# GATv2 layer pair on one core: segment maxima on 128 lanes, row scaling in place, and diagonal weights with ScalarE's lift in the second loop

## The chip, the cores and the metric

One core of a Trainium2 chip runs the whole program. Its engines run side by side, each with its own instruction stream: TensorE (PE, with PEld for its weight loads), VectorE (DVE), ScalarE (ACT), GpSimd (POOL) and the DMA queues of SyncE (SP) and POOL. They meet only at semaphores. The metric is the device time of one execution in microseconds (us); the kernel before takes 1198.49 us (median of three runs, 1198.48 to 1199.0).

## The reference

Everything is float32. There are 625 nodes with 768 features and 20,000 edges, sorted by destination (`dst`).

```
h = relu(layernorm(x))
for two layers (8 heads of 96, then 1 head of 768):
    fs = h @ Ws + bs ; fd = h @ Wd + bd                       # [625, 768] each
    e  = leaky_relu(fs[src] + fd[dst], 0.2)                   # per edge
    logits = sum over a head of e * attn
    m  = segment_max(logits, dst) ; ex = exp(logits - m[dst])
    alpha = ex / segment_sum(ex, dst)[dst]
    out = elu(segment_sum(alpha * fs[src], dst))
    layer 1: h = layer_norm(out + h) * w + b ; layer 2: h = layer_norm(out) * w + b
result = x + h
```

## The kernel before, in words

Edges of one destination are cut into groups of G = 4, a "quad". Each of the 128 lanes holds one quad, and QT = 43 tiles of 128 quads hold all of them. A tile of an edge loop is called a trip here.

Each layer has the same stages:

- **Projection.** TensorE transposes the five node chunks (`transposes`), ScalarE copies the transposes into SBUF (`copy_hT`), and `project(l, n)` makes ten table blocks (n = 0 to 4 for fs, 5 to 9 for fd), 24 matmul records each. VectorE (`table`) adds the bias and some columns, and SyncE stores each block in the DRAM tables. In layer 2 the first `transposes(1, 0)` waits until four chunks of `h` are final.
- **Edge loop.** POOL issues five indirect gathers a trip: four of fs rows (`sources`, two halves j = 0, 1 and j = 2, 3) into `gring`, a ring of three, and one of fd rows (`destinations`) into `fring`. Its waits: `destinations(t)` for the logits of trip t-2, the halves of `sources(t)` for the second and fourth sum of trip t-3. VectorE makes the logits. In layer 2 that is `pair(0)` (an add over two gathered rows), two `dot`s, `pair(1)`, two `dot`s, and `smallest`, which gives the quad's maximum one trip later. The fd row comes to VectorE through PSUM: `lift` (two matmuls with the identity, four records) copies it there, and it stands in TensorE's order between the second and third `add_edge` two trips earlier. ScalarE (`weigh`) makes the exponentials and multiplies the gathered rows in place, in layer 2 four rows of 776 columns a trip; `add_edge` sums the four weighted rows with the identity as weights into PSUM; ScalarE (`save`) puts the sum into `vres`. In layer 1 POOL multiplies the fourth row (`weigh3`).
- **Segment stage** (`segments`). The quads' maxima are to become maxima over a node. TensorE transposes `gmax` to 43 lanes with, in layer 1, 8 x 128 = 1024 columns. VectorE scans forward and backward with `brk`, which holds -1e30 where a new node begins; the edges of each row are carried over lanes by two more transposes, two scans on 8 lanes (1 in layer 2) and a last transpose; then 2 x 8 `scalar_tensor_tensor` put what was carried back into the rows. The difference goes through ScalarE's exp, TensorE transposes it back, and VectorE copies it to `wq`. The constants are made inside the stage. The last trip's four sums are issued between these steps.
- **Items.** 47 pairs (tile, chunk) are summed into the nodes by one-hot matmuls (`item`, 8 records each, `hots` made by VectorE in `hot`). In layer 1 VectorE and ScalarE also scale the rows of `vres` by `wq`. In layer 2 the weight is put into the one-hot instead, and for that `pick` first spreads `wq` over the items (16 small instructions on VectorE).
- **Nodes** (`nodes`): division, ELU, layer norm, in three groups of chunks.

The order on every engine is the order written out in the program; the loops of the middle trips are real loops on TensorE, ScalarE and VectorE (three trips a turn) and are unrolled on POOL. The lines that matter: `pair` L945, `dot` L998, `smallest` L1003, `lift` L1318, `add_edge` L1308, `weigh` L601 and L609, `save` L616 and L617, gathers L517 and L522, scans L1041 and L1043, carrying back L1069, `transposes` L1204, `project` L1217, `item` L1353 and L1356.

Of the kernel before, what the change touches and what calls it, by code (L numbers as in the profile page):

```python
# [18 lines left out]
def gnn_kernel(nc, x, src, dst, W1s, b1s, W1d, b1d, attn1, ln1_w, ln1_b,  # L19
# [26 lines left out]
    ITEMS = QT + NC - 1  # L46

# [8 lines left out]
    with ctx:  # L56
# [13 lines left out]
        gmax = sb("gmax", [P, QT, H1])  # L70
        mask = sb("mask", [P, QT, G])
        srcq = sb("srcq", [P, QT, G], i32)
        dstrow = sb("dstrow", [P, QT], i32)
        dstq = sb("dstq", [P, QT])
# [7 lines left out]
        picked = sb("picked", [P, QT])  # L82
        wsel = sb("wsel", [P, ITEMS])
# [14 lines left out]
        dstT = sb("dstT", [QT, P])  # L98
# [98 lines left out]
        iota_lo = cz([P])  # L197
        srcf = cz([QT, G])


        def combine_views(H):
            cg = Carve(gflat[:, G * ROW:2 * G * ROW])
            v = {}
            v["brk"] = cg([H * P + 1])
            v["fwd"] = cg([H, P])
            v["outer"] = cg([2, P])
            v["change"] = cg([P + 1])
            v["edgeq"] = cg([2, H])
            v["edge"] = cg([2, H])
            v["dqe"] = cg([QT, 2])  # L210
            v["link"] = cg([2 * QT + 1])
            v["val"] = cg([QT, 2])
            v["sf"] = cg([QT, 2])
            v["sm"] = cg([QT, 2])
            v["back"] = cg([2, H])
            cg = Carve(gflat[:, 2 * G * ROW:])
            v["mT"] = cg([H, P])
            v["seg"] = cg([H, P])
            v["zrow"] = cg([512], bf16)
            v["w"] = wq[:, :, 0:H]  # L220
            v["iota"] = gflat[:, HOTS + 4 * D:HOTS + 4 * D + P]
            return v
# [3 lines left out]
        assert HOTS + 4 * D + P <= RING * G * ROW  # L226
# [43 lines left out]
        e0_ready = sem("e0_ready")  # L270
        dst_mm = sem("dst_mm")
# [54 lines left out]
        ORDER = ((0, 1, 3, 2), (0, 1, 2, 3))  # L326
        ROWS = [((0, P),)] * (NC - 1) + [((0, NLAST - 1), (NLAST - 1, NLAST))]
# [47 lines left out]
        def _(sp):  # L375
# [51 lines left out]
            for l in range(2):  # L427
# [6 lines left out]
                sp.wait_ge(dlt_ready[l], QT)  # L434
                sp.dma_start(lnw, params[l][5].partition_broadcast(P)).then_inc(ln_in, 16)
# [26 lines left out]
        def _(po):  # L462
# [78 lines left out]
            def weigh3(t):  # L541

                po.wait_ge(exp_done[0], t + 1)
                row = gring[:, t % RING, G - 1, 0:D].rearrange("p (h d) -> p h d", h=H1)
# [3 lines left out]
            for l in range(2):  # L548
# [29 lines left out]
        def _(act):  # L578
# [56 lines left out]
            for l in range(2):  # L635
# [47 lines left out]
                if l == 0:  # L683
                    for c in range(1, NC):
                        copy_hT(1, c)
# [769 lines left out]
```

## Time and profile before

| | us |
|---|---|
| median of the runs | 1198.49 |
| the profiled execution | 1199.67 |
| its span | 1197.5 |
| first edge loop, first pair add to last logits | 125.5 to 563.6 |
| first segment stage, to the first item | 563.6 to 587.8 |
| second edge loop, first fd row landed to last dots | 762.2 to 1095.9 |
| second segment stage, to the first item | 1096.1 to 1110.7 |

Of the span TensorE is busy 86%, VectorE 82%, POOL 55%, ScalarE 49%. A busy share is an average over stages with different limits; what a change in a stage is worth is read from the waits in that stage. Times in the rows are from the start of the span.

### The profile page before, as it was taken

The numbers are of one execution on the slowest core, as the hardware profiler recorded it, in microseconds if no ns is written. First come the engines' busy times: TensorE is split into PE (matmuls) and PEld (weight loads), VectorE is DVE, ScalarE is ACT, GpSimd is POOL, SyncE is SP. The second block draws the span as 40 slices with busy tenths as digits, with TensorE's granted clock in tenths as the row PEclk, the third lists the DMA queues.
The fourth block names the chain that finished last, engine by engine and source line by source line (L and its number), as shares of the span: only waits on it lengthen the run. The fifth ranks groups of instructions, "written<-read, shape, count | busy, mean of one in ns | idle before, by whom it ended". The sixth has DMA issues, their size and how long they took to land.

```text
span 1197.5 us, 14932 instructions
## 1 busy us (share of the span) xinstructions
PE 1026.0 (86%) x4289; PEld 669.2 (56%) x4289; DVE 982.6 (82%) x1475; ACT 585.1 (49%) x1611; POOL 655.3 (55%) x543
## 2 busy tenths in 40 slices
PE   5997588888888888888699899398999899998895
PEld 4654455555565555555488565144444444444785
DVE  6773799999999999999786744589999999997635
ACT  2000377777777777777533200056666555555012
POOL 1276488888878888885000002257777677772000
PEclk9999699999999999999799899789999999999898
DMA  7213477677767777763102314368888788885001
GB/s 272 107 56 121 146 203 199 197 199 198 199 176 200 198 198 197 197 199 114 77 2 79 119 52 149 120 187 262 265 265 264 254 266 264 264 259 192 2 27 39
DMA packets 46669, 203.16 MB, mean 170 GB/s; under 512 B 9190, under 2 KB 9816, under 8 KB 46376
## 3 DMA queue, kind: packets, MB, share of 16 engines
q0 software_dynamic: 35776, 170.96, 47.7%
q1 hardware_dynamic: 10856, 31.73, 7.1%
q8 instruction: 20, 0.33, 0.1%
q14 instruction: 17, 0.14, 0.0%
HBM read 190.43 MB, written 12.23 MB: 169 GB/s over the span
## 4 chain that ended last, share of the span: by engine, by line
PE 41%; DVE 31%; issue 18%; ACT 5%; DMA 3%; POOL 2%; DVEq 1%; ACTq 0%; SPq 0%; POOLq 0%
PE ps L1217 14%; DVE z L945 13%; PE ps L1308 10%; PE ps L1353 10%; DVE z L993 7%; PE ps L1318 5%; ACT gring L609 3%; DVE lgt L963 1%; DMA gring<-fs_table,srcq 1%; POOL gring L517 1%; DVE lgt L967 1%; ACT dlt L605 1%; PE ps L1356 1%; DVE gmax L970 1%; DMA fring<-fd_table,dstrow 1%
## 5 line engine op out<-in xcount | busy, mean ns | idle before, releaser
L517 POOL DMA_INDIRECT gring<-fs_table,srcq x344 | 431.6, 1255 | 294.7 <-DMA fs_table<-vres 152.8
L1308 PE MATMUL ps<-gring,ident 128*128 128x388 f32 x1376 | 503.2, 505 | 87.5 <-POOL gring L545 36.7
L1308 PEld LDWEIGHTS ps<-gring,ident 128*128 128x128 f32 x1376 | 250.7, 192 | 298.9 <-POOL gring L545 61.6
L601 ACT ACTIVATE gring<-gring 128x96 f32<-128x96 f32 x1032 | 278.8, 360 | 1.4
L945 DVE TENSOR_TENSOR z<-gring,ps 128x1540 f32<-128x1540 f32 x86 | 151.1, 1757 | 31.0 <-PE ps L1318 31.0
L945 DVE TENSOR_TENSOR z<-gring,fring 128x1552 f32<-128x1552 f32 x86 | 153.5, 1785 | 17.5 <-DMA fring<-fd_table,dstrow 12.2
L998 DVE SCALAR_TENSOR_TENSOR z<-z,a 128x770 f32<-128x770 f32 x172 | 158.5, 959 | 1.5
L993 DVE SCALAR_TENSOR_TENSOR z<-z,a 128x1536 f32<-128x1536 f32 x86 | 152.4, 1772 | 2.9
L1353 PE MATMUL ps<-vres,gring 128*128 x564 | 147.9, 403 | 6.7 <-DVE gring L1090 3.7
L609 ACT ACTIVATE gring<-gring,dlt 128x776 f32<-128x776 f32 x172 | 147.9, 930 | 1.4
L522 POOL DMA_INDIRECT fring<-fd_table,dstrow x86 | 109.8, 1277 | 69.4 <-DMA fd_table<-vres 29.0
L1294 PE MATMUL ps<-z,ident 128*128 128x128 f32 x860 | 118.2, 285 | 0.0
L1353 PEld LDWEIGHTS ps<-vres,gring 128*128 128x128 f32 x564 | 103.1, 196 | 19.1 <-issue 8.4
L1294 PEld LDWEIGHTS ps<-z,ident 128*128 128x128 f32 x860 | 104.0, 194 | 0.0
L1217 PE MATMUL ps<-gring,vres 128*128 128x384 f32 x240 | 85.6, 518 | 2.8 <-issue 1.8
L1318 PE MATMUL ps<-fring,ident 128*128 128x512 f32 (+1 forms) x172 | 66.7, 512 | 16.7 <-DMA fring<-fd_table,dstrow 9.3
L1217 PE MATMUL ps<-vres 128*128 128x384 f32 x240 | 77.7, 485 | 0.0
L959 DVE TENSOR_REDUCE redu<-z 128x16 f32<-128x1536 f32 x43 | 75.4, 1753 | 1.5
L605 ACT ACTIVATE dlt<-neglog,gmax 128x4 f32<-128x4 f32 x43 | 13.0, 301 | 129.6 <-DVE gmax L1003 129.6
L513 POOL DMA_INDIRECT srcq<-src_win,gmax x43 | 41.8, 971 | 58.1 <-DVE gmax L889 45.3
L545 POOL TENSOR_TENSOR gring<-gring 128x768 f32<-128x768 f32 x43 | 65.8, 1530 | 9.8 <-ACT gring L596 9.1
L1217 PEld LDWEIGHTS ps<-gring,vres 128*128 128x128 f32 x240 | 48.1, 204 | 36.4 <-issue 8.2
(242 smaller groups left out, 815.6 us busy)
## 6 DMA issues: line engine op xcount, KB each, us to landing
gring<-fs_table,srcq POOLq DMA_INDIRECT x344, 4.7
fs_table<-vres SPq DMA_DIRECT2D x10, 388.0 KB, 2.3
fd_table<-vres SPq DMA_DIRECT2D x10, 388.0 KB, 3.0
gring<-in_L_gnn_W1s_dram SPq DMA_DIRECT2D x1, 2304.0 KB, 10.1
vres<-in_L_gnn_W1d_dram SPq DMA_DIRECT2D x1, 2304.0 KB, 18.2
gring<-in_L_gnn_Wos_dram SPq DMA_DIRECT2D x1, 2304.0 KB, 8.4
vres<-in_L_gnn_Wod_dram SPq DMA_DIRECT2D x1, 2304.0 KB, 10.4
h_saved<-vres SPq DMA_DIRECT2D x1, 1920.0 KB, 8.8
```

Of the source, the lines that this page charges most:

```text
L517: po.indirect_dma_start(gring[:, u, j, :], None, fs_table[l], bass.IndirectOffsetOnAxis(ap=srcq[:, t, j:j + 1], axis=0))\
L522: po.indirect_dma_start(fring[:, u, :], None, fd_table[l], bass.IndirectOffsetOnAxis(ap=dstrow[:, t:t + 1], axis=0))\
L601: last = nc.scalar.activation(part, part, ACT.Copy, scale=gring[:, u, j, D + h:D + h + 1])
L609: nc.scalar.activation(gring[:, u, j, :], gring[:, u, j, :], ACT.Copy, scale=dlt[:, u, j, 0:1]).then_inc(prod_ready[l], 1)
L945: return mark(tt(z[:, two, 0:wide], gring[:, u, two, 0:wide], bc(fd, 1, 2), ALU.add))
L993: return nc.vector.scalar_tensor_tensor(two, two, 0.0, bc(a08[:, 0:D], 1, 2), ALU.max, ALU.mult)
L998: return nc.vector.scalar_tensor_tensor(row, row, 0.0, a08[:, :], ALU.max, ALU.mult, accum_out=neglog[:, u, j:j + 1])
L1217: last = mm(ps[:, b + hf, 0:D // 2], hT[:, k, c * P:(c + 1) * P], (ws, wd[l])[m][:, k, hf * (D // 2):(hf + 1) * (D // 2)], start=(k == 0), ...
L1294: last = mm(to, ident[:, :], parts[:, f, :, :], start=False, stop=(f == FOLD - 1), skip_group_check=True)
L1308: last = mm(ps[:, 2 * u + hf, 0:HALF], ident[:, :], gring[:, u, j, hf * HALF:(hf + 1) * HALF], start=(at == 0), stop=(at == G - 1), skip_g ...
L1318: last = mm(psf[:, 3072 + a:3072 + b], ident[:, :], fring[:, u, a:b], start=True, stop=True)
L1353: mm(psf[:, ds(C * D + k * third, third)], hots[:, i, :], row[:, k * third:(k + 1) * third], start=False, stop=False, skip_group_check=True)
```

## The change

- **Segment stage of layer 1** works on 128 lanes = 16 tiles x 8 heads, in NB = 3 blocks of 128 columns, so 384 columns instead of 1024. Edges are moved across lanes by two matmuls with `in_head` and `head_of`. The carried maxima become start values of a second pair of scans per block (`carried`) in place of the 16 `scalar_tensor_tensor`. The weights come back with three transposes. Layer 2 stays on 43 lanes, with `carried` for one block.
- **Prepared constants.** `brk0`, `brk1`, `link`, `in_tile`, `in_head`, `head_of` and the transposed destinations are made before the first edge loop (`segment_constants`, between tables 7 and 8, plus copies and six more TensorE instructions near tables 1 to 3).
- **Last trip.** In layer 1 POOL multiplies two of the four rows of the last trip, ScalarE two with the save of trip 41 between them, and the sums run in the order 3, 2, 0, 1; the last `save` moves behind the exp.
- **Rows scaled in place** in layer 2: VectorE multiplies each row of `vres` by its weight before that item's one-hot; `pick` for the weights is gone.
- **Diagonal weights** in the second loop: ScalarE makes `diags` = identity times the exponential (128 x 128, four a trip) instead of scaling 776 columns, and `add_edge` uses it as weights over the untouched gathered row. `diags` lies in `lnwb`, so SyncE's load of the layer norm constants waits for the last sum.
- **ScalarE's lift:** one activation of 770 columns to PSUM per trip in place of TensorE's four records, one trip ahead, before `save(t-2)` and `weigh(t)`.
- **Between the layers** `transposes(1, 0)` no longer waits for four chunks, `transposes(1, 1)` comes ahead of `project(1, 0)`, and ScalarE copies both before the last chunk's ELU.

```diff
-                if l:
-                    te.wait_ge(h_ready[1], NC - 1)
                     transposes(l, 0)
+                    te.wait_ge(mean_ready, NC - 2)
+                    transposes(l, 1)
+                    te.wait_ge(mean_ready, NC - 1)
...
-                        nc.scalar.activation(gring[:, u, j, :], gring[:, u, j, :], ACT.Copy,
+                        nc.scalar.activation(diags[:, u, j, :], ident[:, :], ACT.Copy,
                                              scale=dlt[:, u, j, 0:1]).then_inc(prod_ready[l], 1)
+            def lift(t, u, trip):
+                act.wait_ge(rows_in_a[1][u], (trip + 1) * 48)
+                if not isinstance(t, int) or t:
+                    act.wait_ge(loop_step[1], t * PER[1] - 2)
+                nc.scalar.activation(psf[:, 3072:3072 + D + 2], fring[:, u, 0:D + 2], ACT.Copy).then_inc(fd_up, 1)
...
+                    with act.Fori(1, LOOPS) as i:
+                        for u in range(RING):
+                            lift(i * RING + (u + 1), (u + 1) % RING, i + 1 if u == RING - 1 else i)
+                            save(1, i * RING + (u - 2), (u - 2) % RING)
+                            weigh(1, i * RING + u, u)
...
+            def carried(to, runs, of, back, n):
+                step.note(nc.vector.tensor_copy(to[0][:, n * P:n * P + 1], back[:, n, 0:1]))
+                step(nc.vector.tensor_tensor_scan(to[0][:, n * P + 1:(n + 1) * P], runs[:, n * P + 1:(n + 1) * P],
+                                                  of[:, n * P + 1:(n + 1) * P], back[:, n, 0:1], ALU.add, ALU.max))
+                step.note(nc.vector.tensor_copy(to[1][:, (n + 1) * P - 1:(n + 1) * P], back[:, n, 1:2]))
+                return step.note(nc.vector.tensor_tensor_scan(to[1][:, n * P:(n + 1) * P - 1][:, ::-1], ...
...
-                for k in range(2):
-                    for h in range(H):
-                        got = step.note(nc.vector.scalar_tensor_tensor(seg, cb["outer"][0:T, k, :], cb["back"][0:T, k, h:h + 1],
-                                                                       seg, ALU.add, ALU.max))
+                for n in range(blocks):
+                    got = carried((fwd, seg), runs, mx, back, n)
...
-                if l:
-                    pick(wsel, cb["w"].rearrange("p t h -> p (t h)"), 0.0)
...
+                if l and i < QT:
+                    ts(vres[:, i, :], vres[:, i, :], w_of(1)[:, i:i + 1], None, ALU.mult)
+                ts(hots[:, i, :], iota[:, :], rel[:, i:i + 1], None, ALU.is_equal).then_inc(hot_ready[l], 1)
...
+                by = diags[:, u, j, :] if l else ident[:, :]
-                    last = mm(ps[:, 2 * u + hf, 0:HALF], ident[:, :], gring[:, u, j, hf * HALF:(hf + 1) * HALF],
+                    last = mm(ps[:, 2 * u + hf, 0:HALF], by, gring[:, u, j, hf * HALF:(hf + 1) * HALF],
...
-                if above is not None:
-                    lift(t + 2, (u + 2) % RING, above)
```

## Rows read from the trace of the kernel before

**Rows 1.** Windows: stretch, its us; PE, PEld, DVE, ACT, POOL busy (instructions), PEclk, DMA, GB/s
```profile
793.00:1089.00 296.00, 266.10 (x783) 144.15 (x782) 279.80 (x430) 175.38 (x273) 215.17 (x194) 1.00 0.82 262
...
572.00:574.00 2.00, 2.00 (x6) 1.12 (x5) 1.38 (x7) 0.00 (x0) 0.00 (x0) 0.71 0.92 387
```
**Rows 2.** Groups by form, second loop: line engine op shapes xcount | busy us, mean ns
```profile
L1308 PE MATMUL ps<-gring,ident 128*128 128x388 f32 x594 | 209.6, 495 | 26.5 <-ACT gring L609 26.5
...
L998 DVE SCALAR_TENSOR_TENSOR z<-z,a 128x770 f32<-128x770 f32 x148 | 136.4, 959 | 1.3
L945 DVE TENSOR_TENSOR z<-gring,ps 128x1540 f32<-128x1540 f32 x75 | 131.8, 1757 | 13.5 <-PE ps L1318 13.5
L609 ACT ACTIVATE gring<-gring,dlt 128x776 f32<-128x776 f32 x149 | 128.2, 930 | 1.2
```
**Rows 3.** Timeline of a trip, second loop: start, us, instruction [idle before <-releaser]
```profile
853.89 1.76 DVE L945 TENSOR_TENSOR z<-gring,ps 128x1540 f32<-128x1540 f32 x1 [0.29 <-PE ps L1318]
...
859.89 1.46 PE L1318 MATMUL ps<-fring,ident 128*128 128x512 f32 x4
...
860.13 0.96 DVE L998 SCALAR_TENSOR_TENSOR z<-z,a 128x770 f32<-128x770 f32 x1
...
861.38 1.76 DVE L945 TENSOR_TENSOR z<-gring,ps 128x1540 f32<-128x1540 f32 x1 [0.29 <-PE ps L1318]
```
**Rows 4.** POOL: its fs gathers in the first and second loop, and its timeline
```profile
L517 POOL DMA_INDIRECT gring<-fs_table,srcq x164 | 235.4, 1435 | 54.3 <-issue 45.5 <-PE ps L1308 8.8
...
L517 POOL DMA_INDIRECT gring<-fs_table,srcq x143 | 158.0, 1105 | 61.7 <-issue 35.0 <-PE ps L1308 26.7
...
933.22 0.95 POOL L517 DMA_INDIRECT gring<-fs_table,srcq  x1 [2.11 <-issue]
...
946.03 0.95 POOL L517 DMA_INDIRECT gring<-fs_table,srcq  x1 [0.30 <-issue]
```
**Rows 5.** Chain and timeline from the second loop's start, and its last trip
```profile
762.33 2.92 PE ps L1318 x4
...
785.66 1.76 DVE L945 TENSOR_TENSOR z<-gring,ps 128x1540 f32<-128x1540 f32 x1 [4.62 <-PE ps L1318]
...
793.06 1.76 DVE L945 TENSOR_TENSOR z<-gring,ps 128x1540 f32<-128x1540 f32 x1 [0.19 <-PE ps L1318]
...
1088.68 1.76 DVE L945 TENSOR_TENSOR z<-gring,ps 128x1540 f32<-128x1540 f32 x1 [0.44 <-PE ps L1318]
```
**Rows 6.** Timeline of the first segment stage, and a scan of the second
```profile
566.97 2.28 DVE L1041 TENSOR_TENSOR_SCAN gring<-gring,ps 43x1024 f32<-43x1024 f32 x1
...
572.06 4.57 PE L1308 MATMUL ps<-gring,ident 128*128 128x388 f32 x8
...
577.05 4.40 DVE L1069 SCALAR_TENSOR_TENSOR gring<-gring 43x128 f32<-43x128 f32 x16
...
587.75 2.92 PE L1353 MATMUL ps<-vres,gring 128*128 x6 [1.02 <-DVE gring L1088]
...
1098.49 0.41 DVE L1041 TENSOR_TENSOR_SCAN gring<-gring,ps 43x128 f32<-43x128 f32 x1
```
**Rows 7.** Timeline between the layers
```profile
669.17 2.82 PE L1204 MATMUL ps<-ident,gring 128*128 128x128 f32 x12 [5.86 <-DVE gring L1164]
...
684.51 0.55 DVE L753 TENSOR_TENSOR vres<-ps,vres 128x384 f32<-128x384 f32 x1
...
690.32 7.91 PE L1217 MATMUL ps<-gring,vres 128*128 128x384 f32 x24
```
**Rows 8.** Timeline after the second loop, and a two-operation scaling of a row
```profile
1096.52 0.18 DVE L1185 TENSOR_SCALAR gmax<-gmax 128x43 f32<-128x43 f32 x1 [0.45 <-ACT dlt L605]
...
1110.68 2.92 PE L1353 MATMUL ps<-vres,gring 128*128 x6 [3.66 <-DVE gring L1090]
...
1117.64 1.54 PE L1353 MATMUL ps<-vres,gring 128*128 x6
...
L1162 DVE TENSOR_SCALAR gring<-gring,mv,rstd 128x768 f32<-128x768 f32 x4 | 2.7, 679 | 0.1
```

More of the change, by code:

```diff
@@ L597, in weigh @@
                     act.wait_ge(exp_done[l], t + 1)
-                    for j in range(G - 1):
+                    for j in range(G - 2 if tail else G - 1):
+                        if tail and j == 1:
+                            save(0, t - 1, (t - 1) % RING)
                         for h in range(H1):
@@ L683, in _ @@
                 if l == 0:
[L684 removed]
+                    for c in range(2, NC):
                         copy_hT(1, c)
@@ L1277, in _ @@
             project(0, 2)
-            te.wait_ge(e0_ready, 1)
-            nc.tensor.transpose(ps[0:QT, 3, 0:P], dstq[:, :], ident[:, :]).then_inc(dst_mm, 1)
+            te.wait_ge(dq_ready, 1)
+            nc.tensor.transpose(ps[0:QT, 3, 0:P], dstq[:, 0:QT], ident[:, :])
+            for b in range(NB):
+                nc.tensor.transpose(ps[:, 3, (1 + b) * P:(2 + b) * P],
+                                    dq8[:, b * TB:(b + 1) * TB, :].rearrange("p t h -> p (t h)"), ident[:, :])
+            for k in range(2):
+                last = mm(ps[0:H1, 2, k * NB * TB:(k + 1) * NB * TB], ends[:, k, :], dstq[:, :], start=True, stop=True)
+            last.then_inc(dst_mm, 1)
             project(0, 3)
@@ new lines, in _ @@
+                if l == 0:
+                    last = mm(ps[0:H1, 3, 0:2 * NB * TB], in_head[:, :], cb["edge"].rearrange("p t k -> p (t k)"),
+                              start=True, stop=True)
+                else:
+                    for k in range(2):
+                        last = nc.tensor.transpose(ps[0:1, 3, k * QT:(k + 1) * QT], cb["edge"][0:QT, 0, k:k + 1],
+                                                   ident[0:QT, 0:QT])
+                last.then_inc(seg_mm, 1)
+                add_edge(l, QT - 1, 0, (0, 2)[l])
@@ new lines, in _ @@
+                te.wait_ge(seg_in, 2 * l + 2)
+                if l == 0:
+                    last = mm(ps[:, 2, 0:2 * NB * TB], head_of[0:H1, :], cb["sm"][0:H1, :], start=True, stop=True)
+                else:
+                    for k in range(2):
+                        last = nc.tensor.transpose(ps[0:QT, 2, k:k + 1], cb["sm"][0:1, k:2 * QT:2], ident[0:1, 0:1])
+                last.then_inc(seg_mm, 1)
+                for at in ((1, 2, 3), (3,))[l]:
+                    add_edge(l, QT - 1, 0, at)
```

352 lines of the change are left out of this document (190 added, 162 removed).

## The prediction

> **What bounds the kernel now.** I read the windows first, then the groups of the second loop by form, the timeline of one trip, POOL's timeline, and the timelines of the stretches between the loops. The time is a sum of stages with different limits, and the change touches four of them.
>
> In the second loop VectorE is busy 279.8 of 296 us, TensorE 266.1, at a granted clock of 1.00 [rows 1]. A trip takes 7.49 us, from 853.89 to 861.38, and each first add is preceded by 0.29 us idle that the lift on TensorE ends [rows 3]. So VectorE's work is 7.20 us a trip, and TensorE is late by 0.29 because the lift (1.46 us) stands in its order among the sums. POOL is close behind: it issues five gathers a trip, and where it ran without a wait for TensorE, ten gathers began within 12.81 us (933.22 to 946.03, nine steps of 1.42), which is 7.12 us for five [rows 4].
>
> At the loop's start the third pair add waits 4.62 us [rows 5]: its lift is queued behind sums that wait for the weights. In the first segment stage VectorE does a scan of 1024 columns (2.28 us, twice) and 16 carrying instructions (4.40 us), and the first item starts at 587.75 [rows 6]. Between the layers TensorE waits 5.86 us for the fourth chunk's `h` [rows 7]. After the second loop 14.2 us pass from 1096.52 to the first item [rows 8].
>
> **The change part by part.** The sum is made against the profiled execution, 1199.67 us (span 1197.5).
>
> *Prepared constants.* About 15 VectorE instructions of at most 384 columns, together some 3 us by the 0.41 us of a 128-column scan and its like [rows 6], and six small TensorE instructions. The hiding work is the stream of 43 index gathers on POOL, for which VectorE then waits and which does not start later, since it is released before any of these. I take 0. If that cover were gone: 3 to 4 us.
>
> *First segment stage.* From two scans of the same kind, 43x128 in 0.41 and 43x1024 in 2.28, a column costs 2.09 ns over 0.14 [rows 6]; 384 columns cost 0.95. From the logits of the last trip (563.6) the last sums of trip 41 hold TensorE to about 564.6, three transposes to 565.1, two scans to 567.0, the edges to 567.3, matmul and two small scans to 568.3. TensorE meanwhile does edge 3 (four records, at 0.35 each: 209.6 us over 594 records [rows 2], at the high clock, 2.4 GHz) and then `head_of`, to 569.2. Reduce 0.6, six scans of 127 columns with their copies 3 x 1.05 = 3.2, the difference 0.5: 573.5. Exp about 0.6 (776 columns take 0.93, rows 2), transposes 0.4, copy 0.5: weights at 575.0. The last three sums end at 573.5 at the high clock, and the last save, behind the exp, at 574.9. Before, the first item came 2 us after the weights; so it comes at 577.0, 10.7 earlier. But TensorE idles some 2.4 us before edge 3. After an idle of about 2 us in this same stage the granted clock fell (0.71 in 572 to 574) and eight records took 4.57 [rows 1, 6] instead of eight times 0.35. If that comes again, edge 3 is 0.9 later, and the last sums and the save end at 577.9: gain 7.9. I take 9.5; ends 7.5 and 13 (the upper if the first items, 2.92 for six records against 1.54 later [rows 6, 8], also run warm). The two POOL multiplications are done by 567 and delay nothing.
>
> *Between the layers.* The items end at 663.3 (669.17 less 5.86 [rows 7]); chunks 0 and 1 are long final, so both transposes are done at 664.9 and ScalarE's first copy at 665.1, while chunks 2 and 3 have been read out of the PSUM banks; the first weights were loaded from item 36 on. The first projection then runs 665.1 to 672.9, beside VectorE's work on chunks 3 and 4. The third projection (690.32 before, rows 7) needs VectorE's read of the first table's second half (684.51, rows 7, end 685.06). That follows chunk 4's ELU, which loses the wait for one ScalarE copy and gets two earlier ones: 1.0 sooner. So the third projection starts at 684.05, 6.2 earlier, and from there all ten are TensorE's and keep the lead. Ends 4 and 7.
>
> *Start of the second loop.* The first lift took 2.92 on TensorE at the low clock [rows 5]; on ScalarE 770 columns are priced by the 0.93 of 776 [rows 2]. The second and third lift wait only for the pair before, not for sums. The first add is thus 2.2 earlier, the third could be at 777.4 in place of 785.66. Then the gathers of trip 3 decide, which need the sums of trip 0: these still start cold, about 774.2, two edges in 5.5; issue 2.3 and landing near 4.7 give 786.6, with the lift 787.5 against 793.06 [rows 5]. Gain 5.6; ends 3.5 and 8.3 (sums warm).
>
> *Second loop.* From 793.06 to 1088.68 are 39 trips, 295.6 us, 7.58 each [rows 5]; TensorE loses four records of lift (1.46). Its four edges stay eight matmuls of 388 columns, two records each (495 ns mean duration, overlapping [rows 2]), now with a new weight matrix where the identity was loaded anew for every record anyway: I add nothing. ScalarE exchanges four activations of 776 columns (0.93) for four of 128 and one of 770; it has slack. Its order: lift(t+1) waits for VectorE's second pair of t and ends about 1.0 later, when two dots still run (2 x 0.96); so the add finds it done. VectorE's own 7.20 remains. It can be 7.12, since the accumulator read at the end of a dot runs beside the next instruction, and about 0.35 comes once per three trips for the loop's turn, now hidden in the 0.29: 7.24 on average. 39 x 7.24 = 282.4, and 3 us for stalls like POOL's 2.11 [rows 4]: 285.3, gain 10.3. Ends 2 (POOL or the transfers hold it at 7.5) and 15. For the waits: behind ScalarE's lift(t+1) stand save(t-2), whose sums are done by then, and weigh(t), whose logits come 3.6 us later; the weights for TensorE are ready sooner, since a diagonal is shorter than a row. The sums release POOL's two halves 1.9 us sooner relative to VectorE.
>
> *After the second loop.* `pick` goes (16 dependent instructions from the weights to the first one-hot), its place is taken by one row scaling, at most the 0.68 of two operations on 768 columns [rows 8]. Counting from the last maximum (1096.52 less 0.45, 1096.07 [rows 8]): negation +0.6, trip 41's sums end +0.8, transpose +1.1, two edges +3.8, back and forth with `carried` to +7.2, exp and transpose +7.9, weights +8.2, save +8.5, item +9.6, against +14.6 [rows 8]. Gain 5.0; ends 3.5 and 7.5 (first items warm). Per item VectorE then needs about 0.95 and TensorE 1.5 [rows 8], so VectorE stays ahead. The later loads of the layer norm constants have 40 us of items over them.
>
> Sum: 9.5 + 6.2 + 5.6 + 10.3 + 5.0 = 36.6, so 1163.1 for an execution like the profiled one, and 1162 against the median, which is 1.2 lower. All low ends together: 20.5; all high ends: 51.
>
> **A rule of the skill, weighed.** POOL's issue of a gather takes 0.95 at its shortest, 1.105 on average in the second loop and 1.435 in the first [rows 4]; in the second loop those that are longer begin while a `dot` runs. The Trainium skill, GPSIMD Engine Reference, section Specifications, says that GpSimd's SBUF interfaces are shared with VectorE and contend with instructions in a 2-port mode or with two SBUF inputs. The rows agree in direction (first loop: adds and weighings with two SBUF inputs; second: only the dots). By that rule a denser VectorE stretches POOL; its price is the second rival.
>
> **The rivals.**
> 1. *POOL or the transfers become the bound of the second loop.* For: 7.12 for five gathers is hardly under 7.24, and DMA is busy 0.82 already [rows 1, 4]. Against: TensorE frees the ring sooner, so POOL no longer waits 0.7 a trip. At 7.5 a trip the loop gains 2 instead of 10.3: 1170. Chance 0.22.
> 2. *Slower: POOL's issues stretch as in the first loop.* Five of 1.435 + 0.30 make 8.7 us a trip, 39 x (8.7 - 7.58) = 44 lost in place of 10.3 won, 26 won elsewhere: 1216. It decides from 8.25 a trip on, a mean of 1.35 per issue. Against: the dots' share of a trip only rises from 3.8 in 7.49 to 3.8 in 7.24. Chance 0.04.
> 3. *TensorE's clock falls in the second loop*, since its idle per trip grows from 0.7 to about 1.6 in one piece. For: the fall in rows 1 and 6. Against: a late TensorE has no idle left and recovers. Eight records in 5.5 instead of 2.9 make a trip's sums 11.1; lateness of 2.7 meets a slack of about 2.4 at the gathers. A microsecond each third trip costs 13: 1175. Chance 0.10.
> 4. *The edits cancel:* VectorE gains in one place are waits in the next, as where the lift is hidden but the gathers land no earlier, and the segment stage goes by the sums at the low clock. All low ends: 1178. Chance 0.06.
> Forecast: 0.58, with its own range 1155 to 1169.
>
> **Numbers.** No change can't be told from 0.2%, 2.4 us. Faster: all but rival 2 and a remainder for a mechanism not seen, 0.93; same 0.02; slower 0.05. The range 1153 to 1176 takes in the forecast and rivals 1 and 3.
>
> **What would show it.** Right: pair adds 7.12 to 7.2 apart with 7.5 each third, without idle ended by the lift; the third add about 777, the fourth 787; `transposes(1, 0)` right behind the last item and the third projection 6 us nearer to it; first item 13 to 16 us after the first loop's last logits instead of 24; 10 us after the second's last maximum. Wrong: idle of the pair add ended by a gather in most trips (rival 1); mean issues of 1.3 and more (2); PEclk under 0.9 in the second loop (3); ScalarE's lift ending an add's wait, if the activation into PSUM takes over 1.8 us.

## The result and the profile after

| | before | after |
|---|---|---|
| median, us | 1198.49 | 1157.49 (four executions, 1154.3 to 1160.5) |
| profiled execution, its span | 1199.67, 1197.5 | 1154.31, 1152.5 |

The ratio is 0.966 with a 95% interval of 0.9632 to 0.9689. The profiled execution of after is the fastest of its four, 3.2 us under their median; where the 45.0 us between the two spans went is therefore not quite where the 41.0 us between the medians went. By stage, from the two timelines (gain positive; the last logits are taken at the start of the subtraction behind the last maximum, 563.38 and 565.14, and an item or a projection at its first matmul):

| stretch | before | after | gain |
|---|---|---|---|
| start to the first pair add | 125.54 | 127.32 | -1.8 |
| to the last logits of the first loop | 437.84 | 437.82 | 0.0 |
| to the first item | 24.37 | 14.90 | 9.5 |
| first to last item of layer 1 | 73.89 | 71.16 | 2.7 |
| last item to third projection | 28.68 | 22.61 | 6.1 |
| to the last `fd` row landed | 71.87 | 73.88 | -2.0 |
| to the fourth first add of loop 2 | 30.87 | 22.72 | 8.2 |
| 39 trips | 295.62 | 279.09 | 16.5 |
| to the last maximum's end | 7.39 | 7.39 | 0.0 |
| to the first item of layer 2 | 14.61 | 9.54 | 5.1 |
| from there to the end | 86.8 | 86.1 | 0.7 |

The second loop of after by windows and by form (the columns are those of [rows 1] and [rows 2]). TensorE's share has sunk from 90% to 76%, VectorE is busy 279.4 of 282 us, and its pair add, which sat idle 13.5 us for TensorE's lift [rows 2], now sits idle 1.7:
```profile
771.00:1053.00 282.00, 214.51 (x627) 115.85 (x627) 279.35 (x434) 126.11 (x319) 217.49 (x195) 1.00 0.86 276
```
```profile
L1372 PE MATMUL ps<-gring,lnwb 128*128 128x388 f32 x627 | 215.1, 496 | 67.5 <-ACT lnwb L620 67.5
L528 POOL DMA_INDIRECT gring<-fs_table,srcq x156 | 179.8, 1153 | 48.3 <-issue 47.7 <-PE ps L1372 0.6
L1059 DVE SCALAR_TENSOR_TENSOR z<-z,a 128x770 f32<-128x770 f32 x158 | 145.6, 959 | 1.3
L1006 DVE TENSOR_TENSOR z<-gring,ps 128x1540 f32<-128x1540 f32 x79 | 138.5, 1753 | 1.7 <-ACT ps L628 1.4
```
A trip of after, to be held against [rows 3]. The lift ends at 856.65, while the last dot runs and 0.26 us before the next first add, and first adds follow each other by 7.11 us, 856.91 to 864.02, with no idle:
```profile
855.83 0.82 ACT L628 ACTIVATE ps<-fring 128x770 f32<-128x770 f32 x1 [2.48 <-DMA gring<-fs_table,srcq]
...
856.91 1.75 DVE L1006 TENSOR_TENSOR z<-gring,ps 128x1540 f32<-128x1540 f32 x1
...
862.71 0.82 ACT L628 ACTIVATE ps<-fring 128x770 f32<-128x770 f32 x1 [2.24 <-DMA gring<-fs_table,srcq]
...
864.02 1.75 DVE L1006 TENSOR_TENSOR z<-gring,ps 128x1540 f32<-128x1540 f32 x1
```
The loop's start, which answers to [rows 5]. The third add no longer waits for a lift behind sums; the fourth, at 770.41, waits 0.36 for a lift that a gather held:
```profile
747.69 0.82 ACT L628 ACTIVATE ps<-fring 128x770 f32<-128x770 f32 x1 [62.73 <-DMA fring<-fd_table,dstrow]
...
754.88 1.28 ACT L616 ACT_TABLE_LOAD   x1
...
758.48 12.66 PE L1372 MATMUL ps<-gring,lnwb 128*128 128x388 f32 x32 [20.19 <-ACT lnwb L620]
...
763.60 0.94 POOL L528 DMA_INDIRECT gring<-fs_table,srcq  x1 [4.28 <-PE ps L1372]
...
769.56 0.82 ACT L628 ACTIVATE ps<-fring 128x770 f32<-128x770 f32 x1 [3.23 <-DMA gring<-fs_table,srcq]
...
770.41 1.76 DVE L1006 TENSOR_TENSOR z<-gring,ps 128x1540 f32<-128x1540 f32 x1 [0.36 <-ACT ps L628]
```
The first segment stage, which answers to [rows 6]. TensorE sits idle 3.01 us, VectorE 1.17 us for the matmul that stands behind an edge, and the items run warm, at 1.55 us each, from the first one on. (Warm and cold are used below for TensorE's two levels: a granted clock of 1.00, 2.4 GHz, and of 0.50, 1.2 GHz.)
```profile
566.91 0.95 DVE L1103 TENSOR_TENSOR_SCAN gring<-brk,ps 128x384 f32<-128x384 f32 x1 [1.58 <-PE ps L1444]
...
569.81 0.32 PE L1456 MATMUL ps<-gring,in_head 128*8 128x96 f32 x2 [3.01 <-DVE gring L1108]
...
571.96 4.18 PE L1372 MATMUL ps<-gring,ident 128*128 128x388 f32 x12
...
572.06 0.26 DVE L1125 TENSOR_TENSOR gring<-ps,in_tile 128x96 f32<-128x96 f32 x1 [1.17 <-PE ps L1466]
...
577.53 0.52 DVE L1135 COPY wq<-ps 128x344 f32<-128x344 f32 x1 [1.16 <-PE ps L1485]
...
580.04 1.55 PE L1405 MATMUL ps<-vres,gring 128*128 x6 [0.94 <-DVE gring L1145]
```
Between the layers [rows 7] and after the second loop [rows 8]. The transposes follow the last item at once; the third projection is 6 us nearer to it, but takes 9.65 in place of 7.91:
```profile
652.72 1.51 PE L1259 MATMUL ps<-ident,gring 128*128 128x128 f32 x12
...
654.57 7.98 PE L1272 MATMUL ps<-gring,vres 128*128 128x384 f32 x24 [0.34 <-ACT vres L597]
...
673.81 9.65 PE L1272 MATMUL ps<-gring,vres 128*128 128x384 f32 x24 [2.21 <-DVE vres L792]
...
1056.73 0.16 DVE L1068 TENSOR_REDUCE gmax<-neglog 128x1 f32<-128x4 f32 x1
...
1065.39 0.62 DVE L1144 TENSOR_SCALAR vres<-vres,wq 128x776 f32<-128x776 f32 x1
...
1066.43 2.92 PE L1405 MATMUL ps<-vres,gring 128*128 x6
```

### The profile page after: what moved, and what is told of

It is laid out like the page before. It is cut to its first block, busy times and chain, and to the rows that moved or that the text cites. A ratio compares the mean times of both kernels' runs of the same rounds, so it can differ in the third digit from the quotient of the medians.

```text
span 1152.5 us, 14595 instructions
## 1 busy us (share of the span) xinstructions
PE 958.4 (83%) x4110; PEld 633.0 (55%) x4110; DVE 989.4 (86%) x1487; ACT 525.8 (46%) x1646; POOL 657.7 (57%) x542
## 4 chain that ended last, share of the span: by engine, by line
DVE 30%; PE 28%; issue 19%; POOL 18%; DMA 2%; ACT 2%; DVEq 1%; SPq 0%; ACTq 0%; POOLq 0%
POOL gring L528 15%; DVE z L1006 13%; PE ps L1272 13%; PE ps L1405 10%; DVE z L1054 7%; POOL fring L533 3%; PE ps L1372 2%; DVE lgt L1024 1%; DVE lgt L1028 1%; DMA gring<-fs_table,srcq 1%; PE ps L1408 1%; DMA fring<-fd_table,dstrow 1%; DVE gmax L1031 1%; DVE stats L742 1%; DVE z L1059 0%
## 5 line engine op out<-in xcount | busy, mean ns | idle before, releaser
L528 POOL DMA_INDIRECT gring<-fs_table,srcq x344 | 439.6, 1278 | 253.2 <-DMA fs_table<-vres 135.9
L1372 PE MATMUL ps<-gring,lnwb 128*128 128x388 f32 x688 | 237.8, 499 | 87.7 <-ACT lnwb L620 87.7
L1372 PE MATMUL ps<-gring,ident 128*128 128x388 f32 x688 | 256.1, 507 | 52.5 <-POOL gring L556 36.7
L1372 PEld LDWEIGHTS ps<-gring,lnwb 128*128 128x128 f32 x688 | 128.1, 191 | 195.7 <-ACT lnwb L620 85.4
L1372 PEld LDWEIGHTS ps<-gring,ident 128*128 128x128 f32 x688 | 121.9, 192 | 163.1 <-POOL gring L556 61.5
L1405 PE MATMUL ps<-vres,gring 128*128 x564 | 144.5, 396 | 3.0 <-POOLq L583 1.0
L533 POOL DMA_INDIRECT fring<-fd_table,dstrow x86 | 104.9, 1220 | 66.3 <-DMA fd_table<-vres 29.0
L628 ACT ACTIVATE ps<-fring 128x770 f32<-128x770 f32 x43 | 35.1, 817 | 169.4 <-DMA gring<-fs_table,srcq 93.6
L1405 PEld LDWEIGHTS ps<-vres,gring 128*128 128x128 f32 x564 | 100.9, 192 | 14.2 <-issue 4.3
L1272 PEld LDWEIGHTS ps<-gring,vres 128*128 128x128 f32 x240 | 48.0, 203 | 38.6 <-issue 10.3
```

What stands on the lines that cost most here:

```text
L528: po.indirect_dma_start(gring[:, u, j, :], None, fs_table[l], bass.IndirectOffsetOnAxis(ap=srcq[:, t, j:j + 1], axis=0))\
L533: po.indirect_dma_start(fring[:, u, :], None, fd_table[l], bass.IndirectOffsetOnAxis(ap=dstrow[:, t:t + 1], axis=0))\
L1272: last = mm(ps[:, b + hf, 0:D // 2], hT[:, k, c * P:(c + 1) * P], (ws, wd[l])[m][:, k, hf * (D // 2):(hf + 1) * (D // 2)], start=(k == 0), ...
L1372: last = mm(ps[:, 2 * u + hf, 0:HALF], by, gring[:, u, j, hf * HALF:(hf + 1) * HALF], start=(at == 0), stop=(at == G - 1), skip_group_chec ...
L1405: mm(psf[:, ds(C * D + k * third, third)], hots[:, i, :], row[:, k * third:(k + 1) * third], start=False, stop=False, skip_group_check=True)
```

## The experiments

"Changed kernel" is the kernel after. A trip's time below is the first add of trip 42 less that of trip 3, over 39. The twelve runs came in three sets of four, each set on a chip of its own, with the kernel before beside them (medians 1197.8, 1199.1, 1199.5).

### The lift back on TensorE (e1)
```diff
-                            lift(i * RING + (u + 1), (u + 1) % RING, i + 1 if u == RING - 1 else i)   # ScalarE
...
                 add_edge(l, t, u, 1)
+                if above is not None:
+                    lift(t + 2, (u + 2) % RING, above)   # TensorE: two matmuls
```


> The changed kernel with the lift put back on TensorE (two matmuls per trip among the sums, two lifts ahead of the loop); the diagonals and everything else stay. Theory A (the loop's gain is the lift's: VectorE no longer waits for TensorE): the trips from the fourth add on go from 7.16 us back to 7.45 to 7.6, each first add is again preceded by about 0.3 us idle that the lift ends, and the start of the loop (last fd rows landed to fourth add) grows from 22.7 by 5 to 8 us; in all 1157.5 + 12 to 17 + 5 to 8, that is 1174 to 1183. Theory B (the diagonals free the ring sooner, and that paces the loop): the trips stay at 7.2 or less and only the start is lost, 1162 to 1166.

Measured: 1178.05 us, ratio 0.9828 (0.9811 to 0.9846), 20.6 above the changed kernel. A trip took 7.53, and the idle of the pair add is back (the third number, 15.1 us before 73 adds, where it was 1.7 before 79):
```profile
L996 DVE TENSOR_TENSOR z<-gring,ps 128x1540 f32<-128x1540 f32 x73 | 128.1, 1755 | 15.1 <-PE ps L1372 14.7
```
From the landing of the `fd` rows to the fourth add it lost 7.2 (5.1 behind the first add, 2.1 in the first lift itself), in the 39 trips 14.4. Theory A. So the lift is half of the whole change.

### The diagonals undone (e2)
```diff
-                        nc.scalar.activation(diags[:, u, j, :], ident[:, :], ACT.Copy,
+                        nc.scalar.activation(gring[:, u, j, :], gring[:, u, j, :], ACT.Copy,
```


> The changed kernel with the diagonals undone: in the second loop ScalarE again scales the four gathered rows of a trip (776 columns each) and TensorE sums them through the identity; ScalarE's lift and all else stay. Theory A (VectorE paces the loop, TensorE and ScalarE have slack): ScalarE grows by 4 x 0.5 us a trip to about 6 of 7.16, the sums end 0.5 to 1 us later, nothing is late for it, and the time stays within 4 us of 1157.5. Theory B (the diagonals are a part of the gain, through ScalarE's queue, where the lift then stands behind four rows of 0.93, or through the ring that is freed sooner): the trips grow by 0.1 to 0.3 us, 1161 to 1170, with idle of the pair add ended by the lift or the gathers.

Measured: 1158.50 us, ratio 0.967 (0.9656 to 0.9685); a trip 7.14. ScalarE's four activations of a trip take 3.4 us where the diagonals take 1.3, and nothing is late for it:
```profile
L1006 DVE TENSOR_TENSOR z<-gring,ps 128x1540 f32<-128x1540 f32 x75 | 131.5, 1754 | 1.0 <-ACT ps L628 0.9
L620 ACT ACTIVATE gring<-gring,dlt 128x776 f32<-128x776 f32 x150 | 129.1, 930 | 1.2
```
Theory A: the diagonals bring nothing that can be told here.

### The lift alone in the kernel before (e7)
```diff
+                    lift(t + 1, (t + 1) % RING, (t + 1) // RING)   # ScalarE, psf <- fring
+                    save(1, t - 2, t - 2)
+                    weigh(1, t, t)
```


> The kernel before with one part of the change only: the second loop's lift is an activation of ScalarE (in the order lift(t+1), save(t-2), weigh(t)); rows are scaled by ScalarE as before, and the segment stages, the transition and the constants are the old ones. Theory A (lift and loop stand alone, nothing of it leans on the other parts): trips of 7.58 become 7.12 to 7.2 and the loop's start loses 5 to 8 us; 1197.8 less 20.5 (what putting the lift back has cost) is 1177, with 1175 to 1180. Theory B (the gain needs the other parts, the earlier release of the ring or the diagonals): trips stay above 7.3, 1183 and more.

Measured: 1177.71 us, ratio 0.9834 (0.9799 to 0.9869), 21.4 under the kernel before of its set. A trip took 7.22 on average (281.6 us over the 39), a little above theory A's 7.12 to 7.2: 30 of them took 7.11 or 7.12, and the rest lies in a few long ones. The single part, put in alone or taken out alone, is worth the same 21 us: theory A, the lift leans on no other part.

### Less work for VectorE (e3), for POOL (e4), and for both (e12)
Three kernels that leave work out, to see what would hold a trip if VectorE did not:
```diff
-                row = z[:, j, 0:D + 2]           # one dot less: its row has 2 columns
+                n = D + 2 if j else 2
+                row = z[:, j, 0:n]
...
-                    destinations(l, t, u)        # one gather less, in layer 2
                     if l == 0:
+                        destinations(l, t, u)
```


> The changed kernel, where in the second loop one of the four dots of a trip covers 2 columns in place of 770 (the first logit is then wrong; that part of the computation is left out). It takes about 0.8 us of VectorE's work from each trip and nothing from POOL, TensorE or the transfers. Theory A (VectorE alone paces the loop at 7.16, POOL merely keeps up): a trip falls to 6.3 to 6.5 us, and the kernel by 28 to 35 us to some 1125. Theory B (POOL's five gathers, 7.0 to 7.1 us, are as long as VectorE's work): the trip stays at 7.0 to 7.15, the kernel at 1151 to 1157, and the pair add waits for gathers. Between them if POOL's issues get shorter when VectorE is less busy: 6.7.

> The changed kernel, where in the second loop from the fourth trip on the destination rows are not gathered again (the rows of the first three trips are used over and over; the logits are then wrong). It takes one of five gathers of a trip from POOL and a fifth of the bytes from the transfers, and leaves VectorE's instructions as they are. Theory A (VectorE paces): a trip stays at 7.1 to 7.16, the kernel within 3 us of 1157. Theory B (POOL or the transfers pace the trip or stretch VectorE's instructions): a trip falls below 7.0, the kernel below 1151.

> The changed kernel where in the second loop one dot of four covers 2 columns and the destination rows are not gathered again from the fourth trip on (both parts of the computation are left out). With one dot less alone a trip took 6.76 us, with one gather less alone 7.11. Theory A (at 6.76 it was POOL's five gathers or the transfers that held the trip): a trip now falls to VectorE's own work, 7.11 less 0.80, 6.3 us, and the kernel to 1121 to 1125. Theory B (something else, TensorE or ScalarE's order of work, held it at 6.76): the trip stays at 6.7 to 6.8, the kernel at 1138 to 1140.

Measured: one dot less 1139.82 us (1139.2 and 1140.4), a trip 6.76; one gather less 1156.19 (1155.2 and 1157.1), a trip 7.11; both less 1133.6 and 1139.5, a trip 6.66. The groups of POOL's source gathers and of the pair add, first with one dot less:
```profile
L528 POOL DMA_INDIRECT gring<-fs_table,srcq x157 | 159.7, 1017 | 50.7 <-issue 48.2 <-PE ps L1373 2.5
L1006 DVE TENSOR_TENSOR z<-gring,ps 128x1540 f32<-128x1540 f32 x79 | 138.7, 1755 | 17.8 <-ACT ps L628 17.5
```
with one gather less:
```profile
L528 POOL DMA_INDIRECT gring<-fs_table,srcq x153 | 178.3, 1165 | 92.7 <-PE ps L1372 56.3 <-issue 36.4
...
L1006 DVE TENSOR_TENSOR z<-gring,ps 128x1540 f32<-128x1540 f32 x76 | 133.2, 1753 | 0.7 <-ACT ps L628 0.7
```
with both less:
```profile
L528 POOL DMA_INDIRECT gring<-fs_table,srcq x155 | 160.5, 1035 | 97.0 <-PE ps L1373 59.8 <-issue 37.2
L1006 DVE TENSOR_TENSOR z<-gring,ps 128x1540 f32<-128x1540 f32 x78 | 137.0, 1756 | 13.8 <-ACT ps L628 13.4 <-DMA gring<-fs_table,srcq 0.2
```
In the changed kernel POOL issues without a pause (of its 48.3 us idle ahead of source gathers TensorE ends 0.6) and looks like a second bound. It is not: without one gather a trip is only 0.04 shorter, at 7.11, theory A of e4. Without one dot it is 0.40 shorter and not 0.80, the case that e3 puts between its theories: POOL issues back to back and its issues are shorter, 1.017 us instead of 1.153. That alone looks as if POOL's five gathers held it. But with the gather gone too it was to be 6.3 by theory A of e12 and was 6.66, just under the 6.7 to 6.8 of theory B: taking a gather from POOL gave 0.10 and no more. POOL then waits again for TensorE's sums (59.8 us), and the lift for the gathers; the chain through the ring of three slots (sums, gather, landing, lift, add, dots, weights) is the likely holder, which no run took apart. So VectorE's own work, 7.11, is the first limit; the next lies near 6.7, and what it is stays open.

### The old transition between the layers (e5)
```diff
-                        copy_hT(1, 1)                # ScalarE, before the last chunk's ELU
...
+                    te.wait_ge(h_ready[1], NC - 1)
                     transposes(l, 0)
-                    te.wait_ge(mean_ready, NC - 2)
-                    transposes(l, 1)
-                    te.wait_ge(mean_ready, NC - 1)
```


> The changed kernel with the transition between the layers put back: TensorE waits for the fourth chunk's h before it transposes the first, and ScalarE copies the second chunk's transpose after the last chunk's ELU. Theory A (as forecast: VectorE's chain through chunk 4 loses a wait and two copies, and the third projection follows it): from the last item to the third projection the 21.1 us become 26 to 27.5, and the kernel comes to 1157.5 + 5 to 6.5, that is 1162 to 1164. Theory B (only the first two projections move, the third waits for VectorE's tables anyway, whose own work is as long): 1 to 2.5 us, 1158.5 to 1160.

Measured: 1160.12 us (1156.5 to 1163.0), ratio 0.9667 (0.9632 to 0.9701), which by itself can't be told from the changed kernel. The trace is sharper: from the last item to the third projection 28.09 in place of 22.61 (5.5), but to the first add of the second loop 101.45 in place of 97.44, only 4.0. The third projection took 7.91 there:
```profile
684.38 7.91 PE L1271 MATMUL ps<-gring,vres 128*128 128x384 f32 x24
```
Neither theory: the lead is as large as A says, and a quarter or more of it is given back, because in the changed kernel TensorE stands idle 2.2 us in front of the third projection and runs its start at the lower clock (9.65 us). The filled kernel (e8) confirms it: with that idle filled the third projection takes 7.98.

### The weights picked into the one-hots (e6)
```diff
-                    ts(vres[:, i, :], vres[:, i, :], w_of(1)[:, i:i + 1], None, ALU.mult)
+                    ts(hots[:, i, :], iota[:, :], rel[:, i:i + 1], wsel[:, i:i + 1], ALU.is_equal, ALU.mult)
```


> The changed kernel where the second layer's weights go into the one-hots again: 16 dependent instructions of VectorE between the weights and the first item (picking the weight of each item), and no scaling of the summed rows by VectorE. Theory A (the items wait for that chain, and VectorE's 0.9 us per item is hidden under TensorE's 1.54): from the last maximum to the first item 9.5 becomes 12.3 to 13, the kernel 1160 to 1161.5. Theory B (the scaling, 43 x 0.6 us, holds back the items by as much as the pick did): within 1 us of 1157.5.

Measured: 1161.46 us (1158.3 to 1165.7), ratio 0.970 (0.9665 to 0.9734). From the last maximum to the first item 12.34 in place of 9.54, and from the first to the last item it took 72.7, as in the changed kernel (72.8):
```profile
1057.98 0.16 DVE L1068 TENSOR_REDUCE gmax<-neglog 128x1 f32<-128x4 f32 x1
...
1070.48 2.92 PE L1409 MATMUL ps<-vres,gring 128*128 x6 [2.85 <-DVE gring L1146]
```
Theory A in the trace: 2.8 of the 5.1 us of this stage are the pick.

### The changed kernel again (e9), and where its spread comes from


> The changed kernel as it is, a second time, beside the three others of this set on the same chip. If its spread (1154.3 to 1160.5 in four executions) comes from stretches of low granted clock behind idles of TensorE, its executions spread over some 5 us again, around 1157, and the profile's last logits to first item of the first segment stage lies between 14.7 and 17.6 us, longest where the windows of the stage show 0.5.

Measured: 1156.71 us (1154.9 to 1159.1), ratio 0.964 (0.9623 to 0.9658). Its profile (the slowest of the five) shows the same 3.0 us idle as above, but then the granted clock was at 0.51, that is at 1.2 GHz: the edge took 2.95 us where it took 1.57, VectorE waited 2.63 where it waited 1.17, and the first items were cold again. The timeline, and one window of 2 us:
```profile
569.96 0.46 PE L1456 MATMUL ps<-gring,in_head 128*8 128x96 f32 x2 [3.01 <-DVE gring L1108]
...
570.35 2.95 PE L1372 MATMUL ps<-gring,ident 128*128 128x388 f32 x4
...
573.81 0.26 DVE L1125 TENSOR_TENSOR gring<-ps,in_tile 128x96 f32<-128x96 f32 x1 [2.63 <-PE ps L1466]
...
581.79 2.92 PE L1405 MATMUL ps<-vres,gring 128*128 x6 [0.48 <-DVE gring L1145]
```
```profile
570.00:572.00 2.00, 2.00 (x5) 1.08 (x6) 0.69 (x2) 0.88 (x4) 0.00 (x0) 0.51 1.03 367
```
Nine profiles have this stage in the same form (the changed kernel twice, and seven variants that differ elsewhere). From the last logits to the first item it took 14.90 in two of them, 16.4 to 16.5 in five, and 17.6 in two. To the last item it took 86.1 in the first profile of the changed kernel and 90.3 in the second: one and the same program is 4.2 us apart by this stage and its first items alone, and its first four executions spread over 6.2. The expectation held: the five spread over 4.2 around 1156.7, with 16.5 us in the stage and the clock at its lower level there.

### The idles filled (e8)
```diff
+                    for _ in range(18):      # first segment stage; 14 ahead of the third projection
+                        nc.tensor.transpose(ps[:, 6, 0:P], ident[:, :], ident[:, :])
+                    for _ in range(28):      # ahead of the second loop
+                        mm(ps[:, 4, 0:3 * P].rearrange("p (a n) -> p a n", a=3), ident[:, :], bc(ident[:, :], 1, 3),
+                           start=True, stop=True)
```


> The changed kernel with idle of TensorE filled by work whose result nobody reads: 18 transposes of the identity (2.5 us at the high clock) in the 3.0 us idle of the first segment stage, 14 of them (1.9 us) in the 2.2 us idle ahead of the third projection of the second layer, and 28 matmuls of 384 columns (18.5 us) in the 20 us ahead of the second loop. Theory A (the granted clock falls after these idles, and that costs 0 to 2.7 us in the first segment stage, 1.7 in the third projection and about 1 at the loop's start): the third projection takes 7.9 to 8.0 in place of 9.65, the first segment stage takes 14.7 to 15 us from the last logits to the first item in every execution, and the median comes to 1153 to 1155. Theory B (the clock goes its way whatever fills the gaps, or what is late there meets a wait anyway): within 1.5 us of 1157.5; if the filling is itself late, up to 1160.

Measured: 1150.79 us (1149.4 to 1152.4, six executions), ratio 0.960 (0.9575 to 0.9625). The third projection takes 7.98, behind 0.71 us idle, and the window in which the first sums of the loop run reads 1.00, where the same window of the changed kernel reads 0.50:
```profile
674.32 7.98 PE L1272 MATMUL ps<-gring,vres 128*128 128x384 f32 x24 [0.71 <-DVE vres L792]
```
```profile
758.00:760.00 2.00, 2.00 (x8) 1.19 (x7) 2.00 (x3) 0.39 (x2) 0.49 (x1) 1.00 0.40 93
```
The fourth add comes without a wait, the segment stage took 14.82, and the six executions lie within 3 us. Theory A holds at the third projection and at the loop's start. In the first segment stage one profile can't tell, since two of the nine unfilled ones took 14.90. The median came lower than theory A's 1153. It is the fastest kernel here that leaves nothing out: 0.960 of the kernel before, where the changed kernel has 0.966 and, in the third set, 0.964; the medians are 5.9 to 6.7 apart, but on different chips. And not all of it need be the filling: of the 4.1 us between the two profiled spans (1152.5, 1148.4), 1.7 lie behind the first item of layer 2 (86.1 against 84.4), where nothing was filled. There the clock fell at the first items in one profile and stayed up in the other, and in e11, which fills nothing, the same stretch also took 84.4. What each of the three fills gives was not measured singly.

### One edge moved ahead, without filling (e11) and with it (e10)
```diff
-                add_edge(l, QT - 1, 0, (0, 2)[l])    # between the two matmuls of the edge values
+                add_edge(l, QT - 1, 0, 0)            # ahead of both, in the idle
```


> The changed kernel with that edge moved ahead, and nothing filled. Theory A (the idle of 3.0 us is what lets the clock fall, and the edge stood in VectorE's chain): TensorE works 1.4 us within the idle, no window of the stage shows a clock under 0.9, last logits to first item is 13.5 to 14.0 us, and the kernel is 1.2 to 3 us faster than the changed one, 1154 to 1156. Theory B (the remaining idle, about 1 us, and the light work are enough for the clock to fall): 15 us and more in the stage and no gain.

> The kernel with the filled idles (e8), with one more step: in the first segment stage the last trip's edge that GpSimd weighs is summed in the idle of TensorE ahead of the edge values' matmul, not between that matmul and the one that hands the values back; 6 transposes of the identity fill what is left of the idle. Theory A (VectorE's chain sets this stage, and TensorE's edge stands in it with 1.17 us): the first item comes 1.0 to 1.3 us nearer to the last logits, 13.5 to 13.9, and the kernel is about 1.2 us faster than e8, 1149.5. Theory B (TensorE's sums of the last trip end this stage, since the three edges left take 4.2 us either way): the same as e8, 1150.8.

Measured: without filling 1155.07 us (1153.6 to 1158.6), ratio 0.9637 (0.9618 to 0.9656); with filling 1153.60 (1150.9 to 1153.8), ratio 0.9616 (0.9601 to 0.9632). In both the first item came 14.2 us after the last logits, 0.6 nearer than in e8 and not 1.0 to 1.3, and VectorE's wait of 1.17 became 0.55. But then the clock fell behind it, in the items. The first two of the filled kernel, and the window at their start:
```profile
577.84 2.71 PE L1405 MATMUL ps<-vres,gring 128*128 x6 [0.94 <-DVE gring L1145]
...
580.64 1.96 PE L1405 MATMUL ps<-vres,gring 128*128 x6
```
```profile
578.00:580.00 2.00, 2.00 (x6) 1.55 (x7) 2.00 (x5) 2.00 (x9) 0.00 (x0) 0.52 0.04 8
```
They cost 1.6 us more than two warm ones, so the last item came 87.05 after the logits, against 85.98 in e8. On one chip with the changed kernel, every execution of the filled variant (up to 1153.8) is below every one of the changed kernel (from 1154.9), 3.1 between the medians. This is the comparison on one chip that bears out the filling, though the moved edge is in it too; alone, its median is 1.6 lower. The unfilled variant can't be told from the changed kernel, though its median fell where its theory A had it. Theory A of both was right that VectorE's chain sets the stage, and gave it too much, 13.5 to 14.0 where 14.2 was measured; the filled variant brought nothing over e8.

## Why the prediction was right, and where not

The forecast was 1162 with 1153 to 1176; measured 1157.5. The bound of the loop, the sign and the two largest terms (second loop, first segment stage) held; of the others the start of the second loop came out above the transition and not below it. Several terms were mis-sized, and the misses cancel in part. Point by point:

*Prepared constants, taken as 0.* The first pair add came 1.8 later in the profile. Over all twelve profiles with the new preparation it stands at 125.3 to 127.4, mean 126.5, against 125.5 in both profiles with the old one: a loss of about 1 between the means, where nothing was taken and 3 to 4 would have been uncovered. The twelve are 2.1 apart among themselves, and no run took it apart.

*First segment stage, taken 9.5.* Measured 9.5, by luck in part. The prediction had 10.7 for the high clock and 7.9 for a fall behind an idle of 2.4; measured were 9.5 at the high clock and 7.9 in most profiles with the fall. The fall was foreseen with its price. What was short was the chain at the high clock, 12.9 from the logits to the weights instead of 11.4: the first scan began after 1.8 instead of 1.5, the second scan took 1.48 where the price from rows was 0.95, the way from the edges through both matmuls 2.4 instead of 1.9, exp and transposes and copy 1.7 instead of 1.5. Warm items (2.7) were left to the upper end and came in the profiled execution.

*Between the layers, taken 6.2.* The lead at the third projection was 6.1, but "keep the lead" failed: 2.0 went back by the loop's start, 1.7 of it in the third projection at the lower clock, and undoing the part shows 4.0. The step that failed is that a bound read at one instruction was carried on unchanged, though it stood behind a new idle of 2.2 us; the prediction had priced just such a fall in the first segment stage.

*Start of the second loop, taken 5.6; measured 8.2.* The steps were right, the term was mis-sized. From the first add to the first sums it took 9.84, not 11. ScalarE's table load of 1.28 us explains that piece. Before, it began when the first maximum was known, in the chain:
```profile
775.77 1.28 ACT L605 ACT_TABLE_LOAD   x1 [76.04 <-DVE gmax L1003]
```
After, it began behind the second lift, while ScalarE had nothing else to do (754.88 above). The two first edges took 5.1 instead of 5.5, since the cold clock lasted 4 us of them and not to their end. And from the first gather to the lift that waits for its rows it took 5.96 (763.60 to 769.56), not the 7.0 that were put in for issue and landing, and the lift 0.85 instead of 0.9. That is 1.2, 0.4 and 1.0, together the 2.6.

*Second loop, taken 10.3; measured 16.5.* The largest error, and nearly all of it in two allowances. The trip was taken as 7.24, made of 7.12 and 0.35 each third trip for the loop's turn; but no row shows such a turn. In the kernel before, 29 of the 39 trips took 7.49 or 7.50, turns among them, and after, 33 took 7.11 or 7.12. And 3 us of stalls for POOL were put in; 279.09 less 39 x 7.11 leaves 1.8, of which 1.2 is the first of the 39 trips. The mechanism (VectorE paces, the lift was its only wait, the diagonals add nothing on TensorE) is shown by the lift's two experiments, by the diagonals' and by the kernel with one gather less.

*After the second loop, taken 5.0; measured 5.1,* of which the pick is 2.8.

*The rivals.* 1 (POOL or the transfers as the bound): refuted by one gather less. What comes next is some 0.4 us behind VectorE, and the kernel with both less speaks against POOL alone. 2 (POOL's issues stretch): the direction was right, 1.105 [rows 4] to 1.153, and 1.017 with one dot less, far from the 1.35 from which it decides. The Trainium skill, GPSIMD Engine Reference, section Specifications, says that GpSimd's SBUF interfaces are shared with VectorE and contend with its instructions of two SBUF inputs. The trace agrees: in the 39 trips of after, the 117 gather issues that begin beside a pair add, which reads one input from SBUF, took 0.95 us each, and the 77 that begin beside a dot, which reads two, 1.39 on average. 3 (the clock falls in the second loop): not in the profile of after, although TensorE sits idle 1.6 us in every trip. Single falls do occur: in nine of the twelve profiles with ScalarE's lift the clock fell once to three times in the loop, beside an idle of 1.9 to 2.9 us, and of the kernels that leave nothing out only e7 took over 1 us more for its 39 trips than after (2.5). 4 (the edits cancel): no, though the transition lost a quarter to a third of its lead in this way.

The terms missed sum up as: loop +6.2, start +2.6, warm items +2.7, last stretch +0.7 and 0.1 in the stage after the loop, less 1.8 (preparation), 2.0 (third projection) and 0.1. That is 8.4, the difference of 45.0 and 36.6. Of the medians the forecast missed 4.5, since the profiled execution is the fastest of its four: part of the nearness of 1162 and 1157.5 is that items run warm in one execution and cold in the next.

## What to carry to other kernels

When one engine's small job stands in another engine's wait once a trip, moving it to an engine with slack is worth that wait in every trip, and can be priced alone; here a 770-column copy was half of a change of seven parts. Put an allowance into a sum only if a row shows it: count the trips that would have to be longer by it. An edit that brings TensorE's work forward can leave an idle ahead of it, as here in two stages: look there for the granted clock, and price the next instructions at both levels.

## What was not expected of the hardware

- Idle and clock are not tied one to one. Behind the same 3.0 us idle of the same stage the clock stayed at 1.00 in two of nine profiles and fell in seven. In the second loop the 1.6 to 1.8 us of the usual trips were never followed by a fall; idles of 1.9 to 2.9 us often were, but 2.3 us in e4 and 2.9 us in after were not. And in e10 it fell at items in front of which the engine had been idle for 0.94 us. A fall in the loop (e9): TensorE's row behind the idle, and the window in it:
```profile
1049.95 12.24 PE L1372 MATMUL ps<-gring,lnwb 128*128 128x388 f32 x31 [2.59 <-ACT lnwb L620]
```
```profile
1052.00:1054.00 2.00, 2.00 (x5) 1.07 (x4) 1.97 (x4) 0.88 (x2) 0.00 (x0) 0.50 0.94 255
```
- In the two kernels with idles filled by work that nobody reads, the mean granted clock was 0.976 to 0.980, where the changed kernel has 0.963 to 0.970, and the time was 0.3% (e10, on the same chip) to 0.6% lower (e8, on another).
- POOL's issue of the same gather had means of 1.017 to 1.165 us in these kernels, and in after it was 0.95 beside a pair add and 1.39 beside a dot. So a POOL that issues without a pause is no proof of a bound.
- A scan of 384 columns took 0.95 us in one place and 1.48 just behind it, the first forward from PSUM, the second backward from SBUF. No run says why.
